# Last layer's position bias: only left of the diagonal, in 64x32 tiles, with a constant to the right

## The diff under test

The hidden layer is made with one output-row parity per half of 64 partitions (32 hidden channels times two column parities), so that one product contracts over 64 lanes and writes 32. A chunk then has 16 bias products, not 32. Both the activations and the products cover only the `m` column pairs up to the diagonal block: 64-4c in the upper band and 68+4c (at most 128) in the lower. To the right of it the bias is the same number for every pixel of a channel; it is made once at the start, by four one-column products from `relu(b1)`, and added by VectorE, whose take-out of layer 4 is split in two at `m`. ScalarE makes 16 shorter activations a chunk, not 8 of 256 elements. The row table `norm` grows from 128 to 256 entries, `wm` loads earlier, and in odd turns the bias comes behind `small`.

```diff
+def lower_blocks(c, band):
+    return min(WB, HB + 4 * (c + 1)) if band else HB - 4 * c
...
-            def bias(c, begin):
-                put = psum[:, TURN[4, c] % 2]
-                for h in range(2):
-                    for band in range(BANDS):
-                        for p in range(2):
-                            for z in range(2):
-                                for quad in range(2):
-                                    to = (1 - quad) ^ flipped(4, band, True)
-                                    lanes = slice(HALF * p + QUAD * quad, HALF * p + QUAD * (quad + 1))
-                                    at = HALF * z + QUAD * to
-                                    rhs = hid[lanes, c % 2, 1, 1 - h, :, ::-1] if band else hid[lanes, c % 2, 0, h]
-                                    pe.matmul(put[at:at + QUAD, 2 * band + p, :], wm[lanes, h, :], rhs,
-                                              start=begin and h == 0, stop=False, skip_group_check=True)
+            def bias(c):
+                put = psum[:, TURN[4, c] % 2].rearrange("p g (r w) -> p g r w", w=WB)
+                for band in range(BANDS):
+                    m = lower_blocks(c, band)
+                    for p in range(2):
+                        for quad in range(SLOTS):
+                            odd = quad % 2 ^ flipped(4, band, True)
+                            lanes = slice(HALF * p, HALF * (p + 1))
+                            at = QUAD * quad
+                            rhs = hid[lanes, c % 2, band, odd, :, 0:m]
+                            if band:
+                                rhs = hid[lanes, c % 2, band, odd, :, WB - m:][:, :, ::-1]
+                            pe.matmul(put[at:at + QUAD, 2 * band + p, :, 0:m], wm[lanes, :], rhs,
+                                      start=False, stop=False, skip_group_check=True)
...
                 if TURN[l, i] % 2:
+                    small(True, False)
                     if l == 4:
-                        bias(i, True)
-                    small(l != 4, False)
+                        bias(i)
                     mm = large(False, True)
...
+                        pe.wait_ge(b_out_step, 2)      # ahead of layer 1, chunk 0
...
+            pe.wait_ge(flat_ready, 1)
+            pe.wait_ge(mlp_landed, 16)
+            for quad in range(SLOTS):
+                mm = pe.matmul(psum[QUAD * quad:QUAD * (quad + 1), 1, 0, 0:1], wm[0:HALF, :], flat[0:HALF, :],
+                               start=True, stop=True, skip_group_check=True)
+            mm.then_inc(flat_done, 1)
...
-                for r in range(4):
-                    at = 2 * (4 * c + r)
-                    for band in range(BANDS):
-                        i = HB * band + 4 * c + r
-                        a = act.activation(hid[:, c % 2, band, :, r, :],
-                                           logs[:, band, at:at + SIDE].rearrange("p (w h) -> p h w", h=2), ACT.Relu,
-                                           scale=norm[:, 3, i:i + 1], bias=ml[:, 1:2])
+                for band in range(BANDS):
+                    m = lower_blocks(c, band)
+                    lo = WB - m if band else 0
+                    for odd in range(2):
+                        for r in range(4):
+                            i = ROWS * band + 2 * (4 * c + r) + odd
+                            at = i % ROWS + 2 * lo
+                            a = act.activation(hid[:, c % 2, band, odd, r, lo:lo + m], logs[:, band, at:at + 2 * m - 1:2],
+                                               ACT.Relu, scale=norm[:, 3, i:i + 1], bias=ml[:, 1:2])
...
+            act.activation(flat[:], ml[:, 1:2], ACT.Relu).then_inc(flat_ready, 1)
...
                 for n in range(SLOTS):
...
-                    dve.scalar_tensor_tensor(o[:, n, :].rearrange("p (r w) -> p r w", w=WB), banks_by_row(4, c)[:, n],
-                                             b_out[:], chunk_i(2, c)[:, n], ALU.add, ALU.add).then_inc(read_out[4], 1)
+                    m = lower_blocks(c, n // 2)
+                    for k, (lo, hi) in enumerate([(0, m), (m, WB)]):
+                        if lo < hi:
+                            a = dve.scalar_tensor_tensor(o_rows[:, n, :, lo:hi], banks_by_row(4, c)[:, n, :, lo:hi],
+                                                         b_out[:, k:k + 1], chunk_i(2, c)[:, n, :, lo:hi],
+                                                         ALU.add, ALU.add)
+                    a.then_inc(read_out[4], 1)
...
+            dve.wait_ge(b_out_step, 1)
+            dve.wait_ge(flat_done, 1)
+            dve.tensor_tensor(b_out[:, 1:2], b_out[:, 0:1], psum[:, 1, 0, 0:1], ALU.add).then_inc(b_out_step, 1)
```

More of the change, by code:

```diff
@@ L66 @@
 C_ONE, C_LEFT, C_RIGHT, C_REL, C_ROW = 0, 1, 2, 3, 5
-C_END = C_ROW + ROWS
+C_END = C_ROW + SIDE
 def order_of(s):
@@ L124, in build_program @@
         b = sb("b", [P, NCONV], F32)
-        b_out = sb("b_out", [P, 1], F32)
+        b_out = sb("b_out", [P, 2], F32)
+        flat = sb("flat", [P, 1], F32)
         cst = sb("cst", [P, C_END], F32)
@@ L136, in build_program @@
         ml = sb("ml", [P, 3], F32)
-        wm = sb("wm", [P, 2, QUAD], F32)
+        wm = sb("wm", [P, QUAD], F32)
         scl = sb("scl", [P, 3], F32)
-        norm = sb("norm", [P, 4, ROWS], F32)
+        norm = sb("norm", [P, 4, SIDE], F32)
         absc = sb("absc", [P, 2], F32)
@@ L171, in build_program @@
         out_stored = [sem(f"out_stored{n}") for n in range(SLOTS)]
-        b_out_ready = sem("b_out_ready")
+        flat_ready = sem("flat_ready")
+        flat_done = sem("flat_done")
+        b_out_step = sem("b_out_step")
         ln_step = sem("ln_step")
@@ L229, in _ @@
             sp.dma_start(b[:], biases).then_inc(consts_landed, 16)
+            sp.dma_start(wm[:], mlp[:, 3:]).then_inc(mlp_landed, 16)
             load(2)
@@ L235, in _ @@
                 sp.dma_start(w[l][:], ws[l - 1]).then_inc(weights_landed, 16)
-            sp.dma_start(wm[:].rearrange("p h m -> p (h m)"), mlp[:, 3:]).then_inc(mlp_landed, 16)
             load(5)
@@ L317, in products @@
                     if l == 4:
-                        bias(i, False)
+                        bias(i)
                     mm = small(False, True)
@@ L368, in conv @@
                 else:
-                    if i == 0:
-                        pe.wait_ge(mlp_landed, 16)
                     pe.wait_ge(hid_ready, i + 1)
@@ L443, in _ @@
             take_x(0)
+            act.wait_ge(consts_landed, 64)
+            act.activation(flat[:], ml[:, 1:2], ACT.Relu).then_inc(flat_ready, 1)
             take_x(1)
@@ L532, in result @@
                 dve.wait_ge(conv_done[4], c + 1)
+                o_rows = o[:].rearrange("p n (r w) -> p n r w", w=WB)
                 for n in range(SLOTS):
@@ L546, in _ @@
                                   ALU.mult, ALU.add).then_inc(rel_step, 1)
-            dve.tensor_tensor(b_out[:], b[:, 4:5], ml[:, 2:3], ALU.add).then_inc(b_out_ready, 1)
+            dve.tensor_tensor(b_out[:, 0:1], b[:, 4:5], ml[:, 2:3], ALU.add).then_inc(b_out_step, 1)
+            dve.wait_ge(b_out_step, 1)
+            dve.wait_ge(flat_done, 1)
+            dve.tensor_tensor(b_out[:, 1:2], b_out[:, 0:1], psum[:, 1, 0, 0:1], ALU.add).then_inc(b_out_step, 1)
             dve.wait_ge(rel_step, 2)
@@ L551, in _ @@
             dve.wait_ge(ln_step, 2)
-            dve.tensor_scalar(norm[:, 0, :], cst[:, C_ROW:C_ROW + ROWS], absc[:, 1:2], None, ALU.max
+            dve.tensor_scalar(norm[:, 0, :], cst[:, C_ROW:C_END], absc[:, 1:2], None, ALU.max
                               ).then_inc(norm_step, 1)
@@ L560, in _ @@
             dve.tensor_scalar(norm[:, 3, :], norm[:, 1, :], ml[:, 0:1], None, ALU.mult).then_inc(norm_step, 1)
-            dve.wait_ge(b_out_ready, 1)
+            dve.wait_ge(b_out_step, 2)
             for s in range(1, LAST):
@@ L634, in constants @@
     col = p % QUAD // CH
-    odd = 1 - p % HALF // QUAD
+    col_hid = p % HALF // QUAD
     c[:, C_ONE] = 1.0
@@ L640, in constants @@
     c[:, C_RIGHT] = col == 0
[L641 to L645, removed]
+    c[:, C_REL] = ROWS - 1 - col_hid
+    c[:, C_REL + 1] = 2 - ROWS - col_hid
+    c[:, C_ROW:C_ROW + ROWS] = ROWS - 1 - np.arange(ROWS)
+    c[:, C_ROW + ROWS:] = ROWS + np.arange(ROWS)
     return c
@@ L690 @@
           enumerate(["L0_conv_W", "L1_conv_w1", "L1_conv_w2", "L2_conv_w1", "L2_conv_w2"])]
-    mlp = np.zeros((P, 3 + 2 * QUAD), x.dtype)
+    mlp = np.zeros((P, 3 + QUAD), x.dtype)
     mlp[:, 0] = np.tile(a["L3_conv_W1"][0], 4)
@@ L695 @@
     mlp[:, 2] = np.tile(a["L3_conv_b2"], P // CH)
-    for h in range(2):
-        at = 3 + h * QUAD + h * CH
-        mlp[:, at:at + CH] = np.tile(a["L3_conv_W2"], (4, 1))
+    for p in range(P // QUAD):
+        at = 3 + p % 2 * CH
+        mlp[QUAD * p:QUAD * (p + 1), at:at + CH] = a["L3_conv_W2"]
     scalars = np.stack([np.broadcast_to(a[n], (P,)) for n in
```

## The program it belongs to

```python
x = conv(posit(x), posit(W)) + b
x = conv(relu(conv(x, w1, b1)), w2, b2) + x          # twice, layers 1 and 2
# last layer
rel = jnp.tril(idx[:, None] - idx[None, :])           # 0 on the diagonal and right of it
pos = jnp.maximum(rel.max(axis=-1), threshold)[:, None]
nd = jnp.log(jnp.abs(c * rel) + 1.0) / (jnp.log(jnp.abs(c * pos) + 1.0) + EPS)
h = jax.nn.relu(nd[..., None] * W1[0] + b1)           # 32 hidden channels
bias = jnp.einsum('qkm,mh->qkh', h, W2) + b2          # 16 channels
return x + bias.transpose(2, 0, 1)[None]
```

## Where the time went without the edit

| | |
|---|---|
| three runs | 546.5, 547.14, 547.41 us; median 547.14 |
| profiled execution | 546.44 us; span of its slowest core 544.6 us |
| busy | TensorE 448.2 us (82%), VectorE 359.0 (66%), ScalarE 236.0 (43%), GpSimd 129.6 (24%) |
| chain that ended last | TensorE 62%, VectorE 16%, GpSimd 12%, ScalarE 6% |
| of it, bias products (L271) | 7% |
| mean granted TensorE clock, slowest core | 0.953 |

### Profiler output for the unedited kernel

One profiled execution on the slowest core, in us unless ns is written; L12 is line 12 of the kernel. 1 busy time (PEld: TensorE's weight loads), 2 busy tenths in 40 slices (PEclk: granted clock), 3 DMA queues, 4 the chain that ended last, 5 costly groups with the idle time before them and its releaser, 6 DMA issues.

```text
span 544.6 us, 17539 instructions; the slowest of 8 cores (541.9 to 544.6 us)
## 1 busy us (share of the span) xinstructions
PE 448.2 (82%) x8128; PEld 182.0 (33%) x8128; DVE 359.0 (66%) x496; ACT 236.0 (43%) x270; POOL 129.6 (24%) x153
## 2 busy tenths in 40 slices
PE   0026615558999999999999999899999999999995
PEld 0001101113343344333433334333433344344452
DVE  4999799934949595969696868787887522222403
ACT  3232724106755536363737282818172515143420
POOL 0001301131216411451244123610271211011000
PEclk9997857768999999999999999999999999999998
DMA  6521120200015070606060506060602020203115
GB/s 160 169 87 54 40 78 20 60 1 2 3 27 133 3 156 2 156 4 156 2 158 3 157 2 157 2 156 2 138 4 78 2 79 2 79 3 79 48 34 156
DMA packets 15625, 36.17 MB, mean 66 GB/s; under 512 B 2240, under 2 KB 3008, under 8 KB 15552
## 3 DMA queue, kind: packets, MB, share of 16 engines
q1 hardware_dynamic: 15552, 35.05, 24.8%
HBM read 18.26 MB, written 16.78 MB: 64 GB/s over the span
## 4 chain that ended last, share of the span: by engine, by line
PE 62%; DVE 16%; POOL 12%; ACT 6%; issue 2%; DMA 1%; SPq 0%; DVEq 0%; ACTq 0%
PE psum L288 34%; PE psum L304 21%; POOL t L586 8%; PE psum L271 7%; ACT t L418 5%; POOL t L595 4%; DVE rnd L493 2%; DVE mag L491 2%; DVE big L489 2%; DVE half L485 1%; DVE exps L478 1%; DMA b<-in_b 1%; DVE mag L474 1%; DVE t L524 1%; DVE o L536 1%
## 5 line engine op out<-in xcount | busy, mean ns | idle before, releaser
L288 PE MATMUL psum<-t,w 64*64 64x512 f32 (+1 forms) x2112 | 239.8, 600 | 28.3 <-POOL t L586 12.7
L304 PE MATMUL psum<-t,w 32*32 32x512 f32 (+2 forms) x4224 | 162.5, 601 | 22.1 <-POOL t L604 14.1
L418 ACT ACTIVATE t<-psum,b 128x2048 f32<-128x2048 f32 (+17 forms) x50 | 67.3, 1378 | 202.0 <-PE psum L288 103.2
L586 POOL TENSOR_SCALAR t<-t,cst 128x4 f32<-128x4 f32 (+2 forms) x100 | 75.6, 790 | 312.1 <-ACT t L418 312.1
L288 PEld LDWEIGHTS psum<-t,w 64*64 64x64 f32 x2112 | 80.5, 136 | 185.5 <-issue 166.1
L304 PEld LDWEIGHTS psum<-t,w 32*32 32x32 f32 x4224 | 74.4, 104 | 92.4 <-issue 66.4
L536 DVE SCALAR_TENSOR_TENSOR o<-psum,b_out,t 128x512 f32<-128x512 f32 x64 | 43.6, 744 | 90.8 <-PE psum L288 47.2
L524 DVE SCALAR_TENSOR_TENSOR t<-psum,b,t 128x512 f32<-128x512 f32 x64 | 43.6, 742 | 68.3 <-PE psum L304 58.5
L435 ACT ACTIVATE hid<-logs,ml,norm 128x256 f32<-128x256 f32 x128 | 70.6, 661 | 7.3 <-PE psum L288 7.3
L386 ACT ACTIVATE mag<-x_in 128x1032 f32<-128x1032 f32 (+1 forms) x34 | 34.8, 1025 | 56.6 <-DVE rnd L493 51.1
L288 PE MATMUL psum<-q,wq 64*64 64x512 bf16 x256 | 17.8, 396 | 37.9 <-DVE q L499 37.9
(11 more groups left out here) (33 smaller groups left out, 131.1 us busy)
## 6 DMA issues: line engine op xcount, KB each, us to landing
out<-o SPq DMA_DIRECT2D x64, 256.0 KB, 6.0
x_in<-in_x SPq DMA_DIRECT2D x28, 516.0 KB, 6.4
x_in<-in_x SPq DMA_DIRECT2D x6, 387.0 KB, 6.3
w<-in_w SPq DMA_DIRECT2D x4, 192.0 KB, 5.0
raw<-in_w SPq DMA_DIRECT2D x1, 192.0 KB, 2.6
cst<-in_const SPq DMA_DIRECT2D x1, 66.5 KB, 5.2
wm<-in_mlp SPq DMA_DIRECT2D x1, 32.0 KB, 5.6
scl<-in_scalars SPq DMA_DIRECT2D x1, 1.5 KB, 5.6
```

The source lines that it names most:

```text
L288: mm = pe.matmul(put[HALF * z:HALF * (z + 1), 2 * band + p, lo:lo + n], big_w[lanes, band, dx], cols(src, lanes, 2 * band + z), start=begi ...
L304: mm = pe.matmul(put[at:at + QUAD, 2 * band + p, lo:lo + n], small_w[lanes, band, dx], cols(src, lanes, 2 * band + z), start=begin and dx ...
L418: a = act.activation(t[l][:, :, PITCH + at:PITCH + at + m], banks(l, i)[:, :, off:off + m], ACT.Relu, bias=b[:, l:l + 1])
L586: a = pool.tensor_scalar(edge, edge, cst[:, keep:keep + 1], None, ALU.mult)
```

## Timing with the edit

Run time went down by 2.5%.

Over the undisturbed executions alone (some of the changed kernel's had a lowered TensorE clock on one die, and cores 4 to 7 had in several of the runs below), the changed kernel takes 0.9751 of the time before, 95% interval [0.9727, 0.9774]. With 546.82 us before in those comparisons that is 533.2 us, 13.6 us less. Its profiled execution took 532.96 us, with a span of 531.2 us on the slowest core, where the kernel before had 544.6.

The account below looks back on a forecast made before the run. The prediction took TensorE to bound the kernel from about 150 us and VectorE the start. Bias -14.4 us, last take-out +0.4 and start +0.6 sum to -13.4 us, giving 533.7 us, range 529 to 540.

Parts of the forecast that it names:

- 0.9 us of work: Layer 4 bias on TensorE: 32 matmuls as four full-array rounds, 264 columns on average, take about 0.9 us a chunk.
- the change of tile shape and the filling: Layer 4 bias on TensorE: one more change of tile shape and filling the array cost 0.4 us a chunk.
- 14.4: Bias on TensorE's path: 1.3 us instead of 2.2 in each of 16 chunks, -14.4 us.
- would hide in ScalarE's idle time: ScalarE's 16 short activations: 4.5 us more, within 8.96 us idle; nothing reaches TensorE but perhaps some tenths at the end.
- 0.6 us more a chunk, hidden but for the last: VectorE's split take-outs of layer 4: some 0.6 us more a chunk, hidden but for the last, +0.4 us.
- the row table and the constant: The start, bound by VectorE: longer `norm` table and second bias column add about +0.6 us.
- its costs, 1.0 us: Terms against the gain: +0.4 us for the last take-out and about +0.6 us at the start.

## Afterwards

### Why the prediction was right, and which of its steps were not

**The main cause.** The kernel became 13.6 us faster because TensorE, which is busy for 377 of the 394 us from 150 us on, spends 1.05 us on each chunk's bias and not 2.12: 16 x 1.07 = 17.1 us. Of the 1.07 us, 0.25 come of the tile's shape, with which half as many products do the work: with 64x32 tiles at full width the bias took 1.87 us a chunk. The other 0.82 come of the width, as each product is half as wide in the mean. That kernel took 0.9977 of the time before, 1.3 us less and not 16 x 0.25 = 4.0, since it bears the longer start too, and once waits 1.24 us for ScalarE where the kernel before waits 0.42 us.

**Why both halves of the change were needed.** The prediction counted columns over a full array, for 64x32 tiles only, and got 0.9 us of work from that. It holds because a 64x32 product of either band can use the same eight tiles, so the narrow band's time and the wide band's add up to a constant. It would not hold for the old tiles: with the diagonal's widths in 32x32 tiles the kernel took 0.9853 of the time before, and its bias went from 1.29 us in chunk 0 to 1.77 in chunk 10, the time of the wider band, since each band has eight tiles of its own. With all widths equal and the same sum of columns it took 1.29 us in chunk 10 too, and the kernel 0.9776; from the first bias product to the end cores 0 to 3 took 374.3 us and not 380.5. The Trainium skill, TensorEngine Tiling (Array Packing), in Tiling Modes, lists sixteen tiles of 32x32 and eight of 64x32, which work independently; these runs agree: independent tiles are what lets one band finish early and gain nothing.

**The size of the bias's gain.** The prediction put 0.9 us to the columns and 0.4 us to the change of tile shape and the filling, 1.3 in all, where the old bias had about 2.2. Measured: 1.05, and 2.12 for the old. The step that failed is that 0.4: between the full-width and the cropped run, 992 columns cost 0.82 us, which leaves 0.17 us for everything else. The gain was 17.1 us, not 14.4. The Trainium skill, TensorEngine Tiling (Array Packing), in Tiling Modes, says that changing the tiling mode drains TensorE; in this trace two changes of shape and all the rest of the fixed cost are in those 0.17 us.

**ScalarE.** The prediction said that 16 short activations a chunk would hide in ScalarE's idle time. They do: 5.64 us in place of 4.26 in the stage of chunk 6, with 5.35 us idle behind them. Near the end little is left: the last sixteen (5.68 us) run right up to ScalarE's next take-out. With 64x32 tiles at full width, where sixteen of 128 elements took 6.62 us there, that take-out came later and TensorE waited 1.24 us for it.

**VectorE's split take-out.** The prediction priced it at 0.6 us more a chunk, hidden but for the last. The size is near (3.23 us and not 2.73), the "hidden" failed. VectorE doesn't bound these stages, but what follows its take-out is later by 0.5 us against TensorE, GpSimd's edge masks end 0.5 us later with it (4.79 us and not 4.30), and TensorE waits for them: 7.4 us over five stages, 4.9 before. That is +2.5 us which the sum lacked, and one wait for the take-out itself adds 0.5 (0.85 us and not 0.35). With the take-out unsplit and all else of the change kept, masks and wait went back to 4.29 and 1.03 us, and from the first bias product on cores 0 to 3 took 370.0 us and not 372.9. Why the masks follow VectorE's phase is not shown, only read from the rows: the first mask of the changed kernel, 4 elements a partition, lasts 1.36 us and ends 0.09 us after VectorE's add of two tensors, and the second mask of the kernel before, 12 elements, lasts 1.33 us and ends 0.21 us after its subtraction, as if held by them. The Trainium skill, GPSIMD Engine Reference, Specifications, says that the two engines share SBUF interfaces and contend when VectorE has two SBUF inputs; the masks' ends agree, but no run here took the sharing away.

**The start.** The prediction gave +0.6 us to the row table and the constant. The term was too small: the first bias product starts 1.2 us later (medians of the cores, 156.0 and 157.2 us). With the table of 256 entries alone, the kernel before took 1.6 us more (ratio 1.0029 [1.0018, 1.0039]), and its first bias product started at 157.1. Its reciprocal went from 0.95 to 1.75 us, about 1.0 us with the other three operations on the table, on the engine that bounds the start.

**The sum.** -17.1 for the bias, +1.2 at the start, +2.5 in GpSimd's wait, +0.5 in the wait for the take-out and +0.25 for the last take-out (2.98 us and not 2.73) give -12.65 us; measured -13.6, with 12.4 to 14.9 inside the interval. The traces check most of it: from the first bias product to that of chunk 14, with 14 biases, both kinds of wait and nothing of start or end, the median core took 368.8 us before and takes 356.8. That is 12.0 us less, and 14 x 1.07 - 2.5 - 0.5 = 12.0. Of what is missing in the sum, 0.5 us lies behind the last take-out: from its end to the end of the span it was 3.3 us and is 2.8, for which no run here shows a reason; with it the sum is -13.15 us, and the median spans of the cores, 543.5 and 530.4 us, differ by 13.1. The prediction had the main gain and its cause right; that its 533.7 us came so near 533.2 is luck, as its gain was 2.7 us too small and its costs, 1.0 us, some 3.5 us too small.

### What to carry to other kernels

When products run side by side in tiles of the array, count the columns of each tile and not the mean: halving the work of half of the tiles saves nothing until the others shrink too. Cutting a triangle out of two mirrored bands pays in full only if both bands go through the same tiles. An engine that isn't the bottleneck can still cost time by its phase: look at what comes next on it, and at who ends when it ends. A table doubled at the start costs its full length if the engine that makes it bounds the start.

### What was not expected of the hardware

- The fixed cost of 32 matmuls in 64x32 tiles between 32x32 and 64x64 ones is 0.17 us; that of 64 matmuls in 32x32 tiles is 0.4 us (1.29 us less 4 x 264 columns at 0.83 ns, and 2.12 us less 4 x 512), although no change of shape lies between them and the next `small`.
- An activation of `hid` takes no less than 372 ns even at 4 elements of a partition; one of 128 takes 514 ns in the median, in the run at full width, and one of 256 took 638: sixteen short ones with half the elements took longer than the eight long ones.
- A reciprocal on VectorE costs 6.3 ns a column (0.80 us for 128 more) where the multiply beside it costs 0.5 (0.06 us for 128 more).
